# A gated cross-attention and expert kernel: where the branch to the general path stands, who adds the bias, and when the projection runs

**Profile.** The page is one execution under the profiler, slowest core; times in us unless marked ns, Lnnn a source line. Parts: engine busy times, 40 slices in busy tenths (PEclk is TensorE's granted clock), DMA queues, the critical chain, the costliest instruction groups (busy, mean ns, idle before and its releaser), DMA issues.

```text
span 922.6 us, 16517 instructions
## 1 busy us (share of the span) xinstructions
PE 855.9 (93%) x6216; PEld 216.6 (23%) x6216; DVE 779.1 (84%) x982; ACT 819.0 (89%) x945; POOL 84.8 (9%) x117
## 2 busy tenths in 40 slices
PE   5499999999999999999999999999999999997677
PEld 4322211111111111111111111111111111125376
DVE  7569889899989998999899989999899989943445
ACT  5399999999999999999999999999999999980233
POOL 2343190000000000000000000000000000000325
PEclk9599999999999999999999999999999999996779
DMA  7672235500252000000530000000000000005230
GB/s 189 215 211 78 63 72 87 137 2 1 33 64 34 1 1 2 1 1 7 67 55 1 1 2 1 1 1 1 1 1 2 1 1 2 1 2 179 73 96 18
DMA packets 38986, 39.29 MB, mean 43 GB/s; under 512 B 5018, under 2 KB 34621, under 8 KB 38324
## 3 DMA queue, kind: packets, MB, share of 16 engines
q1 hardware_dynamic: 37748, 36.18, 17.0%
q0 software_dynamic: 864, 1.59, 0.5%
q10 hardware_dynamic: 288, 0.39, 0.1%
HBM read 27.47 MB, written 10.77 MB: 41 GB/s over the span
## 4 chain that ended last, share of the span: by engine, by line
PE 75%; ACT 12%; issue 5%; SPq 2%; DVE 2%; DMA 1%; POOL 1%; ACTq 1%; POOLq 0%; DVEq 0%
PE O L787 39%; PE S L730 25%; ACT work L1021 11%; PE O L730 4%; PE S L987 2%; PE S L996 1%; SPq L456 1%; PE O L834 1%; PE O L864 1%; POOL slot_rows L692 1%; PE S L920 1%; DMA k_parts<-work 1%; ACTq L425 0%; PE O L710 0%; SPq L446 0%
## 5 line engine op out<-in xcount | busy, mean ns | idle before, releaser
L1021 ACT ACTIVATE work<-S 128x1024 f32<-128x1024 f32 x844 | 776.1, 1097 | 9.9 <-PE S L730 8.8
L787 PE MATMUL O<-work,vres 128*9 128x512 f32 x3432 | 456.1, 595 | 0.0
L730 PE MATMUL S<-qst,kst 51*128 51x512 bf16 x1672 | 305.9, 385 | 14.2 <-ACT work L1021 0.5
L730 PEld LDWEIGHTS S<-qst,kst 51*128 51x128 bf16 x1672 | 73.8, 93 | 477.8 <-ACT work L1021 474.1
L1164 DVE TENSOR_SCALAR scratch<-O 128x512 int32<-128x512 f32 x138 | 95.2, 690 | 29.5 <-PE O L730 26.1
L1186 DVE SCALAR_TENSOR_TENSOR scratch<-scratch 128x1024 f32<-128x1024 f32 x92 | 112.9, 1227 | 0.0
L1191 DVE SCALAR_TENSOR_TENSOR scratch<-scratch 128x1024 f32<-128x1024 f32 x92 | 112.8, 1226 | 0.0
L1196 DVE SCALAR_TENSOR_TENSOR scratch<-scratch 128x1024 f32<-128x1024 f32 x92 | 112.0, 1217 | 0.0
L1202 DVE SCALAR_TENSOR_TENSOR scratch<-scratch 128x1024 f32<-128x1024 f32 x69 | 84.0, 1218 | 0.0
L787 PEld LDWEIGHTS O<-work,vres 128*9 128x9 f32 x3432 | 53.8, 88 | 117.9 <-issue 88.6
L730 PE MATMUL O<-qst,kst 51*128 51x512 bf16 x184 | 69.2, 376 | 1.1 <-DVE rest L1212 1.1
(11 more groups left out here) (180 smaller groups left out, 420.9 us busy)
## 6 DMA issues: line engine op xcount, KB each, us to landing
kst<-k_parts SPq DMA_DIRECT2D x36, 236.0 KB
k_parts<-work SPq DMA_DIRECT2D x14, 384.0 KB, 3.2
kst<-in_L_ffn_w_dram SPq DMA_DIRECT2D x16, 256.0 KB, 4.5
kst<-in_ctx_dram SPq DMA_DIRECT2D x5, 640.0 KB, 8.1
work<-in_ctx_dram SPq DMA_DIRECT2D x6, 512.0 KB, 5.2
kst<-k_parts SPq DMA_DIRECT2D x72, 32.0 KB
slot_rows<-blank SPq DMA_DIRECT2D x15, 129.0 KB, 7.1
vres<-slot_rows SPq DMA_DIRECT2D x5, 387.0 KB, 5.6
```

The costliest lines, as they stand in the source:

```text
L730: return nc.tensor.matmul(S[:, bank, :] if bank < S_SLOTS * TAKE else O[:, 1, :], kst[r, 2 * (g % 2) + j // 2, t * P:(t + 1) * P], qst[r, ...
L787: return nc.tensor.matmul(O[32 * j:32 * j + D + 1, 0, :], v, p, start=start, stop=stop, tile_position=(0, 32 * j))
L1021: nc.scalar.activation(probs[:, p0:p0 + count, :], S[:, s0:s0 + count, :], ACT.Exp).then_inc(exp_done, 1)
```

**Timings so far.**

- median of three runs: 926.22 us (924.29 to 926.66)
- the profiled execution: 924.44 us, span 922.6 us
- TensorE matmul busy: 855.9 us, 93% of the span
- VectorE busy: 779.1 us, 84%
- ScalarE busy: 819.0 us, 89%
- GpSimd busy: 84.8 us, 9%
- TensorE's granted clock, mean of the execution: 0.968 of full speed

**Reference program.**

```python
x = x + tanh(g_xattn[0]) * attn(layernorm(x), ctx, w_qkv, w_proj, b_proj)   # 1024 tokens x 128
x = x + tanh(g_ffn[0]) * ffn(layernorm(x), gate_w, w1, b1, w2, b2)

# attn: 16 heads of 8; keys and values are the 6404 context rows and the 1024 tokens
attn = softmax(q * scale @ k.T); out = (attn @ v) @ w_proj.T + b_proj
# ffn: 8 experts (128 -> 512 -> 128), each token goes to the one of the highest router probability
out += where(expert_idx == e, expert_w, 0) * (gelu(x @ w1[e] + b1[e]) @ w2[e] + b2[e])
```

**Modification.** The router, the positions and all that leads to them stand before the branch on every engine; the general path repeats them if it is taken. GpSimd adds tanh(g) times the bias to x during attention, and the bias matmul of each projection tile goes. The four tiles of the first half are projected at steps 89, 93, 97 and 101 of the last unit (of 105), into the bank of the polynomial's scores; the add of this half comes before the last copy of the accumulator. The last inversion is done in quarters, each followed by its normalisation and its tile of the projection, and the minimum of the sums comes behind them. The flag is computed behind the second add. ScalarE loads its table for the square root at the end of attention, and TensorE has ten warm-up matmuls ahead of the router. At the start SyncE stores and reloads the bound rows ahead of two writes of key parts and the first load of values, and VectorE's copy of the tokens' own values stands behind the bound. Several buffers move (rows to the key stack, gathered rows to the work buffer, the current weights to the value buffer).

```diff
+PROJECT_AT = {LUT_FIRST[UNITS - 1] + 89 + 4 * t: t for t in range(TT // 2)}
...
@@ SyncE, start
-            write_parts(4)
-            write_parts(5)
-            load_values(0)
             sp.wait_ge(mp_out, 64)
             for par in range(2):
                 sp.dma_start(qst[64 * par + SHIFT:64 * par + ROWS, :, :],
                              mp.rearrange("i (w a) k -> a i w k", a=2)[par]).then_inc(bound_in, 16)
+            write_parts(4)
+            write_parts(5)
+            load_values(0)
...
@@ GpSimd, during attention
+            nc.gpsimd.tensor_scalar(brow[:, :], brow[:, :], tg[:, 0:1], None, ALU.mult).then_inc(bias_done, 1)
+            pool.wait_ge(bias_done, 1)
+            for t in range(TT):
+                nc.gpsimd.tensor_tensor(xs[:, t, :], xs[:, t, :], brow[:, :], ALU.add).then_inc(xs_biased, 1)
...
@@ TensorE, attention_pe
+            def project(t):
+                if t == 0:
+                    pe.wait_ge(normed, (UNITS - 1) * (base + 1))
+                    pe.wait_ge(taken, 2 * POLY_ALL * (base + 1))
+                    pe.wait_ge(wps_in, 16 * GH)
+                if t >= TT // 2:
+                    pe.wait_ge(last_normed, 4 * base + t - TT // 2 + 1)
+                for g in range(GROUPS):
+                    last = nc.tensor.matmul(attended(t // 4)[:, t % 4, :], U[:, g, t * P:(t + 1) * P], wps[:, g, :],
+                                            start=(g == 0), stop=(g == GROUPS - 1))
+                if t % 4 == 3:
+                    last.then_inc(proj_done, 1)
...
+                if step in PROJECT_AT:
+                    project(PROJECT_AT[step])
+            pe.wait_ge(x1_done, 2 * base + 1)
             spread_sums(UNITS - 1)
-
-            pe.wait_ge(normed, unit0 + UNITS - 1)
-            pe.wait_ge(wps_in, 16 * GH)
-            pe.wait_ge(small_in, SMALL)
-            project(0)
-
-        def project(half):
...
-                last = nc.tensor.matmul(bank, ones1[:, :], brow[:, :], start=False, stop=True)
...
+            for t in range(TT // 2, TT):
+                project(t)
+
+        def route_pe(pe, base):
+
+            for i in range(WARM_TAIL):
+                nc.tensor.matmul(S[:, 5, 0:P], ident[:, :], ident[:, :], start=True, stop=True)
...
@@ TensorE, block
             attention_pe(pe, 0)
 
+            pe.wait_ge(b1_in, 16)
+            nc.tensor.transpose(S[:, 2, 0:EXPERTS * FFC], b1_rows[:, :], ident[0:EXPERTS * FFC, 0:EXPERTS * FFC]).then_inc(b1_turned, 1)
+            route_pe(pe, 0)
+
             pe.wait_ge(flag_done, 1)
             redo = pe.value_load(lflag[0:1, 0:1], min_val=0, max_val=1)
...
@@ VectorE, attention_dve
             scale(last)
+            add_attention(dve, 0, base)
             copy_out(UNITS - 1)
-            invert(UNITS - 1)
-            normalise(UNITS - 1)
...
+            invert_piece(0)
+            for i in range(1, 4):
+                invert_piece(i)
+                normalise_piece(i - 1)
+            normalise_piece(3)
+            nc.vector.tensor_reduce(lmin[:, UNITS - 1:UNITS], O[:, 1, :], axis=AX.X, op=ALU.min).then_inc(lmin_done, 1)
...
@@ VectorE, block
             attention_dve(dve, 0)
...
             nc.vector.tensor_scalar(lneg[:, :], kmax[:, :], -1.0, None, ALU.mult).then_inc(lneg_done, 1)
+            add_attention(dve, 1, 0)
             dve.wait_ge(lall_done, 1)
             nc.vector.tensor_scalar(lflag[:, :], lall[:, :], -L_MIN, None, ALU.is_gt).then_inc(flag_done, 1)
+            route_dve(dve, 0)
             dve.wait_ge(flag_done, 1)
             redo = dve.value_load(lflag[0:1, 0:1], min_val=0, max_val=1)
...
```

More of the change, by code:

```diff
@@ L106 @@
 WARM_FFN = 8
+WARM_TAIL = 10
 WARM = 16
@@ L316, in program @@
         normed = sem("normed")
+        last_linv = sem("last_linv")
+        last_normed = sem("last_normed")
+        lmin_done = sem("lmin_done")
+        bias_done = sem("bias_done")
+        xs_biased = sem("xs_biased")
         dve_step = sem("dve_step")
@@ L556, in _ @@
             with sp.If(redo > 0):
+                sp.wait_ge(owner_done, 1)
+                load_ones(sp, 0)
+                load_ones(sp, 2)
                 for g in range(GROUPS):
@@ L771, in poly_score @@
                     before = [v for v in UNITS_ALL if LUT_FIRST[v + 1] + SUMS_AT < POLY_STEP[d]]
-                    if unit0 + len(before):
-                        pe.wait_ge(linv_done, unit0 + len(before))
+                    if base or before:
+                        pe.wait_ge(linv_done, (UNITS - 1) * base + len(before))
                     key_wait(u, e // 2)
@@ new lines, in route_pe @@
+        def route_pe(pe, base):
+            for i in range(WARM_TAIL):
+                nc.tensor.matmul(S[:, 5, 0:P], ident[:, :], ident[:, :], start=True, stop=True)
+            for t in range(TT):
+                pe.wait_ge(x2n_done, TT * base + t + 1)
+                last = nc.tensor.transpose(S[:, t // 4, (t % 4) * P:(t % 4 + 1) * P], xrow[:, t, 0:C], ident[:, :])
+                if t % 4 == 3:
+                    last.then_inc(transposed2, 1)
+            for t in range(TT):
+                if t % 4 == 0:
+                    pe.wait_ge(evacuated2, 2 * base + t // 4 + 1)
+                last = nc.tensor.matmul(S[:, 5, t * EXPERTS:(t + 1) * EXPERTS], xT[:, t * P:(t + 1) * P], gw_sb[:, :],
+                                        start=True, stop=True)
+            last.then_inc(logits_ready, 1)
+            pe.wait_ge(moe_consts, 6)
+            pe.wait_ge(ones_done, 1)
+            pe.wait_ge(onehot_done, base + 1)
+            flat = picked[:, :, :].rearrange("p t e -> p (t e)")
+            nc.tensor.matmul(S[:, 4, 0:TT * EXPERTS], upper[:, :], flat, start=True, stop=False)
+            for d in range(1, TT):
+                nc.tensor.matmul(S[:, 4, d * EXPERTS:TT * EXPERTS], ones_sq[:, :], flat[:, 0:(TT - d) * EXPERTS],
+                                 start=False, stop=(d == TT - 1))
+            for t in range(TT):
+                last = nc.tensor.matmul(S[:, 3, 0:EXPERTS], ones_sq[:, :], flat[:, t * EXPERTS:(t + 1) * EXPERTS],
+                                        start=(t == 0), stop=(t == TT - 1))
+            last.then_inc(rank_ready, 1)
@@ L870, in _, with attended @@
+        def attended(half):
+            return (O[:, 1, :] if half == 0 else S[:, 3, :]).rearrange("p (t c) -> p t c", t=4)
         @block.tensor
@@ L938, in _ @@
                 pe.wait_ge(fb_rows_in, 96 * UNITS)
+                pe.wait_ge(ones_in, 16 * 8)
                 attention_pe(pe, 1)
[L940 to L969, removed]
+                route_pe(pe, 1)
             for i in range(WARM_FFN):
@@ L1021, in attention_act, with route_act @@
                 nc.scalar.activation(probs[:, p0:p0 + count, :], S[:, s0:s0 + count, :], ACT.Exp).then_inc(exp_done, 1)
+        def route_act(act, base):
+            nc.scalar.activation(unread[:, 2 + 2 * base:3 + 2 * base], one[:, :], ACT.Sqrt).then_inc(act_step, 1)
+            act.wait_ge(x1_stats, base + 1)
+            nc.scalar.activation(std[:, :], mv[:, :, 1], ACT.Sqrt).then_inc(std2_done, 1)
+            nc.scalar.activation(unread[:, 3 + 2 * base:4 + 2 * base], one[:, :], ACT.Exp).then_inc(act_step, 1)
+            for half in range(2):
+                act.wait_ge(transposed2, 2 * base + 1 + half)
+                nc.scalar.activation(xT[:, half * BANK:(half + 1) * BANK], S[:, half, :], ACT.Copy).then_inc(evacuated2, 1)
+            if base == 0:
+                act.wait_ge(b1_turned, 1)
+                nc.scalar.activation(b1T[:, :], S[:, 2, 0:EXPERTS * FFC], ACT.Copy).then_inc(b1_done, 1)
+            act.wait_ge(shifted_logits, base + 1)
+            nc.scalar.activation(le[:, :, :], lt[:, :, :], ACT.Exp).then_inc(router_exp, 1)
         @block.scalar
@@ L1078, in _ @@
             attention_act(act, 0)
+            route_act(act, 0)
             act.wait_ge(flag_done, 1)
@@ L1084, in _ @@
                 attention_act(act, 1)
[L1085 to L1096, removed]
+                route_act(act, 1)
             nc.scalar.activation(unread[:, 1:2], tg[:, 0:1], ACT.Gelu).then_inc(act_step, 1)
@@ L1114, in norm_stats, with layer_norm @@
                 nc.vector.bn_aggr(mv[:, t, :], stats[:, t, :]).then_inc(aggregated, 1)
-        def layer_norm(dve, link, rows, dst, count, stats_done, std_ready, out_done):
+        def layer_norm(dve, link, rows, dst, count, stats_done, std_ready, out_done, base=0):
             dve.wait_ge(aggregated, count)
             nc.vector.tensor_scalar(mv[:, :, 1], mv[:, :, 1], EPS, None, ALU.add).then_inc(stats_done, 1)
-            dve.wait_ge(std_ready, 1)
+            dve.wait_ge(std_ready, base + 1)
             link(nc.vector.reciprocal(rstd[:, :], std[:, :]))
@@ L1128, in copy, with add_attention @@
             return nc.vector.tensor_scalar(dst, src, 1.0, None, ALU.mult)
+        x1 = xrow[:, :, C:2 * C]
+        def add_attention(dve, half, base):
+            rows = slice(4 * half, 4 * half + 4)
+            dve.wait_ge(act_step, 2)
```

(111 more changed lines are left out.)

64 lines of the change are left out of this document (24 added, 40 removed).

**Predicted.** The prediction took the serial chain at the end of attention, through flag, branch, projection and router, as the bound. Its terms, 13.5 - 2.5 + 1.5 = 12.5 us gained, led to 913.5 us, range 908.5 to 918.5.

**Effect.** Faster: a run takes 1.4% less time than it did.

The changed kernel took 912.52 us as the median of four runs (910.96 to 914.26), beside 926.44 us (924.29 to 926.97) for the kernel before on the same chip: a ratio of 0.9855, with a 95% interval of 0.983 to 0.9879. The profiled executions are 12.4 us apart (spans of 922.6 and 910.2 us). First, two lines of the page of the kernel after: TensorE's and the other engines' busy time, and the granted clock in 40 slices (in tenths of full speed).

A forecast was written before the change was run, and what follows sets the result against it.

The forecast's parts named there:

- The second add near 837.5 instead of 851.08: End of attention: branch off the serial chain, four bias matmuls dropped, projection fed in quarters; second add 13.5 us earlier.
- What the branch costs: End of attention: TensorE's next matmul starts 4.4 us after the flag steps end; the change takes the branch out of this chain.
- Attention ends 2.5 us later: Last unit: four projections of about 1.1 us each, with TensorE and ScalarE nearly full, end attention 2.5 us later.
- A better clock in the router: Router, after the second add: a better clock should give back 1.5 us.
- The weights land near 865: Before the experts: weights' transfers start 4 to 5 us later, landing near 865, just ahead of the rows at about 868.
- the sum: Whole kernel: 13.5 us from the earlier second add, minus 2.5 in attention, plus 1.5 in the router, 12.5 us gained.
- At the start: Start of the kernel: no gain counted, because the 6.60 us warm-up ends last there, not the bound rows.
- The rival: Mid-attention: GpSimd's nine bias operations and inserted projections delay scores beyond the tail's gain, about 930 us; chance of slower 0.04.

**Why the prediction held, and where its steps missed.**

The prediction was 913.5 us, with 908.5 to 918.5 as its range and 0.93 for faster; 912.5 us were measured, 13.9 us less than before.

**The main cause** is that the branch to the general path left the serial chain between the end of attention and the scatter. With the branch alone put back ahead of the second half of the projection, the kernel took 922.1 us: 9.6 of the 13.9 us were gone, and the second add came 19.17 instead of 9.62 us after the last copy of attention. With the branch between the second add and the router it took 920.7 us. In the kernel before, TensorE's next matmul came 4.37 us after the flag, and it was then granted half speed (a clock of 0.50 from 840 to 852). After the change that idle time (7.13 us on TensorE) lies beside the last steps of the router and the scatters, where nobody waits for it.

**The second add near 837.5 instead of 851.08, 13.5 us earlier, in the old time frame.** Right. Counted from the last copy of attention it came 13.85 us earlier (9.62 us after it instead of 23.47). The prediction gave no parts for this term. The kernel with the branch put back shows them: 9.55 us are the place of the branch, and 4.3 us the rest of the change.

**What the branch costs was mis-sized.** The prediction put a number only on the 4.4 us between the flag and TensorE's next matmul. With the branch put back ahead of the second half of the projection the kernel lost 9.6 us. Between the last copy and the second add these are 3.9 us in which the projection waited for the flag, where it otherwise overlaps the inversion, 4.8 us of branch, and 0.9 us of a slower projection. With the branch between the second add and the router the kernel lost 8.2 us: the stretch from the second add to the scatter grew by 6.8 us, in which VectorE stood 4.5 us for its branch and TensorE came back at a clock of 0.50, at which ten warm-up matmuls took 4.63 instead of 2.50 us. The experts' stage was about 2 us longer with either place. That this is the branch's doing is not shown: it was 1.6 and 1.8 us longer as well in two kernels that left the branch beside the scatters, one with the first half projected behind the last unit, one with the experts' warm-up ahead of the branch.

**Attention ends 2.5 us later by four projections inside the last unit.** Right in size: from the first score to the last copy it took 785.5 instead of 783.1 us. That the early projection buys more than it costs, which the prediction didn't question, was wrong. With the four tiles behind the last unit the kernel took 908.7 us, 3.8 us less than with the change as it is, of which the traces show 2.9 us at the places that this edit touches. There the tiles run under VectorE's inversion, and the second add came 9.16 instead of 9.62 us after the last copy.

**A better clock in the router gives back 1.5 us.** The direction was right, the size was 0.85 us (13.01 instead of 13.86 us from the second add to the scatter). The granted clock was 0.50 from 840 to 866 before; after the change it is 0.99 and 0.86 in the two windows from 840 to 848, and 0.50 again from 848 on, where TensorE waits for VectorE's router steps.

**The weights land near 865, just ahead of the rows at about 868.** The order was right, and both came some 2 us later: VectorE's wait for the weights ended at 866.73, and the rows came last, with the experts' first transpose at 870.08. The transfers started 7.6 us later than before (844.29 against 836.66), not 4 to 5, as attention ended 3.6 us later. The price was not in the sum: the weights' transfers now run beside the scatters, whose median time to landing rose from 2.6 to 5.0 us, and the stretch from the first scatter to the experts grew by 0.54 us.

**Not in the sum:** the experts' stage was 1.83 us shorter. This is seen in the trace of the kernel after alone; in the four other kernels with the change and one edit it took 41.7 to 42.4 us, as before (41.95), and it went with a clock that rose sooner. It may well be chance.

**At the start** the prediction counted nothing, and the first score came 1.17 us later. In the four other kernels with the same start it came at 44.61 to 45.17, against 45.69 here and 44.52 in the one trace of before. In both traces TensorE's warm-up of 32 passes starts 4.31 us after ScalarE has issued the first key loads (33.68 and 37.99, 35.07 and 39.38), so the time was lost ahead of that. Two things are seen there. The five transfers of context took 9.64 instead of 8.76 us to issue, but 8.66 to 9.19 us in the other four. And the store of the turned projection weights, further back in the same queue, took 3.45 to 3.97 us to issue in all five kernels with the changed start, and 2.55 us before. Between the two stands a load that the change made larger, in a line that the shortened diff leaves out: the bias row now goes to all 128 partitions, 64 KB instead of 0.5 KB. Whether it is the cause is open, as no run put it back.

So the sum of 12.5 us meets the 12.4 us between the two profiled executions, and the 13.9 us of the medians within 1.5. Its three terms came out at 13.85, -2.42 and 0.85 us, 12.28 together. What it left out, 1.83 us won in the experts' stage and 1.17 and 0.54 us lost at the start and at the scatters, cancels to 0.1 us, and that is luck.

**The rival**, that nine bias operations of GpSimd in mid-attention hold up the scores, didn't come about: with them, and without the inserted projection, the units took 783.11 us, beside 783.09 without them. They are not free for VectorE, whose instructions beside them were longer (six of them by about 1.1 us together); attention didn't wait for that. The inserted projections did hold up the scores, by the 2.4 us above.

**Open:** how the 4 us that remain with the branch put back (926.1 to 922.1 us) are divided. From the last copy to the second add that kernel took 4.3 us less than the kernel before (19.17 instead of 23.47). The inversion in quarters has no part in these: the flag came 7.81 us after the last copy, and 7.68 us in the kernel before. Nor has the add of the first half, behind which VectorE waited 6.42 us for the second half in the kernel before. From the first matmul behind the branch to the second add it took 6.59 instead of 11.41 us. The bias matmuls that went stand on the chain of before with about 0.72 us for each of four tiles, 2.9 us in all; the other 2 us are the remaining passes, which took 6.44 us at a granted clock of 0.58 (from 843 to 850) and some 8.5 us at 0.50 before. Against this stand the 2.4 to 3.1 us lost in the last unit. This is read from traces whose spans are only 1.3 us apart (922.6 and 921.3 us); no run took one of the parts out alone.

**What to carry to other kernels.**

A branch that is almost never taken belongs behind work that doesn't need its answer, at a place where the engines wait anyway; its price on a serial chain was here its own wait of 4.4 to 4.8 us, and with it whatever had to wait for the flag (3.9 us of projection) or ran behind it at a slow clock. Before work is moved into a loop to take it off the tail, see whether the loop has room (here two engines were full) and whether the tail hasn't more: an inversion of 3.4 us on another engine hid the same tiles, and TensorE was granted full speed from 828 to 840 where they filled its idle time. When a chain gets shorter, look for the transfer that now starts later or collides: the weights came within 0.6 us of being the new limit.

**What the runs showed of the hardware.**

A branch over a long body that is not taken took TensorE 4.4 us in the kernel before, from the end of the flag to the next matmul, 4.8 us with the branch put back ahead of the second half of the projection, and VectorE 4.52 us where it stood at the router. DMA queues of the kernel before in the window from 835 to 840, which holds the flag and TensorE's restart (packets, MB, share of 16 engines):

```profile
q1 hardware_dynamic: 293, 0.34, 28.0%
q14 instruction: 3, 0.02, 1.7%
q8 instruction: 1, 0.02, 1.2%
```

Beside the weights' packets four of the instruction queues appear in it; in the whole execution of 922.6 us there are 86. In the kernel after, where the weights fill the DMA engines during the branch (a share of 1.11 from 852 to 858), TensorE's idle time was 7.13 us; there the body that it jumps over is longer too, and no run separates the two. The Trainium skill (Runtime: NRT & Kernel Launch, Instruction fetch mechanics) says that a taken branch to a page of instructions that isn't loaded has to wait for a DMA fetch of it; the instruction packets in this window agree with that, and don't prove it.

GpSimd's eight additions of the bias took 0.45 to 1.45 us each; they started at 136.7 to 144.1 us, while VectorE was busy. VectorE's instructions on SBUF beside them, from 136.1 to 143.8, took longer than the same ones at this place of the kernel before: 1.29 to 1.48 us instead of 1.21 to 1.25 us for those with two inputs of 128x1024, and 0.94 and 0.95 us instead of 0.68 and 0.78 us for those with one, while its reads of the scores stayed at 0.68 us. The length of attention shows nothing of it.
